# Edge groups of a graph layer: straight-line code on four engines turned into hardware loops

## The edit

In TensorE's, ScalarE's and VectorE's code the eight `BOTH` bodies become one written out (`it` = 0) and a hardware loop over 1 to 7, and the `NONE` bodies become a loop over 9 to 11; `REST` and `END` stay written out. SyncE does the same with its loop over 1 to 6, since body 7 leaves one load of weights out. In the loops `it` is a register: the values of waits and the places of indexed operands are worked out by register instructions. `turns` yields 0 and then the loop's register, so tests on `it` are made by identity.

```diff
         def groups(eng, body):
-            for it in range(NEXP):
+            for it in turns(eng, NEXP):
                 body(it, BOTH)
             body(NEXP, REST)
-            for it in range(NEXP + 1, GROUPS // 2 - 1):
+            with eng.Fori(NEXP + 1, GROUPS // 2 - 1) as it:
                 body(it, NONE)
             body(GROUPS // 2 - 1, END)
...
             if weights == BOTH:
-                return not (it == FIRST and k == 0)
+                return not (it is FIRST and k == 0)
...
-                            if part == PARTS - 1 and weights == BOTH and (k == 0 or it < LAST):
+                            if part == PARTS - 1 and weights == BOTH and (k == 0 or it is not LAST):
                                 load_weights(it + k, 1 - k)
...
-                        if weights in (BOTH, REST) and k == 0 and it > FIRST:
+                        if weights in (BOTH, REST) and k == 0 and it is not FIRST:
                             store_w2(it)
...
-                groups(sp, body)
+                for it in turns(sp, LAST):
+                    body(it, BOTH)
+                body(LAST, BOTH)
+                body(NEXP, REST)
+                with sp.Fori(NEXP + 1, GROUPS // 2 - 1) as it:
+                    body(it, NONE)
+                body(GROUPS // 2 - 1, END)
...
-                        mine = () if it == FIRST and k == 0 else \
+                        mine = () if it is FIRST and k == 0 else \
                             MANY_SLOTS if weights in (NONE, END) else FEW_SLOTS
```

## The computation

```python
def reference(x, src, dst, edge_weight1, ...):     # x 3125x256, 53125 edges sorted by dst
    x = x + _L0_gnn_ref(_layernorm(x), edge_weight1, src, dst, ...)
    x = x + _L0_ffn_ref(_layernorm(x)[None], ...)[0]
    return x

def _L0_gnn_ref(feat, weight, src, dst, W_pool, b_pool, W_self, b_self, W_neigh, b_neigh):
    h = jax.nn.relu(feat @ W_pool.T + b_pool)
    m = h[src] * weight
    neigh = jax.ops.segment_max(m, dst, num_segments=n)
    deg = jax.ops.segment_sum(jnp.ones((src.shape[0],)), dst, num_segments=n)
    neigh = jnp.where((deg > 0)[:, None], neigh, 0)
    return feat @ W_self.T + b_self + (neigh @ W_neigh.T + b_neigh)

def _L0_ffn_ref(x, Wg, bg, W1, b1, W2, b2):
    top_w, top_i = jax.lax.top_k(xf @ Wg + bg, 2)
    w_dense = jnp.sum(one_hot(top_i, E) * softmax(top_w)[..., None], axis=1)
    for e in range(E):
        h = jax.nn.gelu(xf @ W1[e] + b1[e], approximate=False)
        out = out + w_dense[:, e:e + 1] * (h @ W2[e] + b2[e])
```

## The kernel as it stood

| | |
|---|---|
| time, median of 3 (lowest to highest) | 1084.37 us (1083.43 to 1084.54) |
| profiled execution | 1084.54 us, span 1082.8 us |
| busy TensorE / VectorE / ScalarE / GpSimd | 712.5 / 711.6 / 489.9 / 644.3 us |
| gathers of edge rows (L611) on GpSimd | x383, first start 61.0 us, last 597.6 us |
| granted TensorE clock, 60 to 600 us | 0.50 |
| instruction queues q8 and q14 | 0.29 and 0.28 MB |

### Its profile

The page is one execution under the profiler, slowest core; times in us unless marked ns, Lnnn a source line. Parts: engine busy times, 40 slices in busy tenths (PEclk is TensorE's granted clock), DMA queues, the critical chain, the costliest instruction groups (busy, mean ns, idle before and its releaser), DMA issues. The chain is left out here.

```text
span 1082.8 us, 17186 instructions
## 1 busy us (share of the span) xinstructions
PE 712.5 (66%) x4059; PEld 470.4 (43%) x4060; DVE 711.6 (66%) x2014; ACT 489.9 (45%) x1030; POOL 644.3 (59%) x583
## 2 busy tenths in 40 slices
PE   3933444344435344576665397179999999999995
PEld 2621222222212222233332275147777777777773
DVE  3776877877879678666766477935555555555553
ACT  2534444544544355444544143235554545554552
POOL 6767777777777777777777441224443443344342
PEclk9955555555555555555555599579999999999998
DMA  8877688788877876766676384922222222222210
GB/s 248 286 245 239 220 288 296 232 270 280 279 262 242 300 269 231 241 220 226 225 226 222 108 275 156 355 72 39 37 37 41 37 42 44 40 40 44 38 15 1
DMA packets 80146, 188.59 MB, mean 174 GB/s; under 512 B 14283, under 2 KB 44962, under 8 KB 77790
## 3 DMA queue, kind: packets, MB, share of 16 engines
q1 hardware_dynamic: 45772, 114.00, 29.4%
q0 software_dynamic: 32272, 71.54, 25.9%
q10 hardware_dynamic: 2050, 2.49, 0.7%
HBM read 105.30 MB, written 84.57 MB: 175 GB/s over the span
## 5 line engine op out<-in xcount | busy, mean ns | idle before, releaser
L611 POOL DMA_INDIRECT arena<-h_rows,arena x383 | 421.1, 1099 | 122.1 <-issue 82.6
L754 ACT ACTIVATE arena<-arena 128x256 f32<-128x256 f32 x416 | 194.5, 501 | 217.1 <-DMA arena<-h_rows,arena 215.0
L1014 DVE SCALAR_TENSOR_TENSOR arena<-arena 128x256 f32<-128x256 f32 x416 | 198.5, 477 | 139.0 <-ACT arena L754 137.9
L1430 POOL DMA_INDIRECT xs<-ffn_in,q_tok x56 | 58.5, 1045 | 189.4 <-ACT xs L1513 188.2
L1607 PE MATMUL ps<-arena,xs 128*128 x1344 | 156.2, 273 | 2.4 <-DVE xs L1545 2.4
L1583 PE MATMUL ps<-arena,xs 128*128 x672 | 156.6, 383 | 0.9 <-DVE xs L1526 0.9
L1607 PEld LDWEIGHTS ps<-arena,xs 128*128 128x128 f16 x1344 | 130.3, 98 | 32.0 <-issue 7.8
L1545 DVE SCALAR_TENSOR_TENSOR xs<-ps,sh,xs 128x512 f16<-128x512 f32 x112 | 78.9, 746 | 88.1 <-ACT xs L1506 88.1
L1497 ACT ACTIVATE xs<-xs 128x512 f32<-128x512 f32 x112 | 70.6, 630 | 102.6 <-DVE xs L1536 101.1
L1025 DVE TENSOR_SCALAR arena<-arena 128x128 bf16<-128x128 bf16 x416 | 111.8, 269 | 0.0
L1437 POOL DMA_INDIRECT out_dram<-xs,q_tok x56 | 88.6, 1583 | 33.1 <-ACT xs L1513 17.1
(11 more groups left out here) (250 smaller groups left out, 1057.3 us busy)
## 6 DMA issues: line engine op xcount, KB each, us to landing
running_max<-arena SPq DMA_DIRECT2D x104, 512.0 KB, 3.8
arena<-in_L_ffn_W_dram SPq DMA_DIRECT2D x16, 1024.0 KB, 6.4
w_parts<-arena SPq DMA_DIRECT2D x8, 1024.0 KB, 10.3
arena<-h_rows,arena POOLq DMA_INDIRECT x383, 3.7
arena<-w_parts SPq DMA_DIRECT2D x5, 1024.0 KB, 7.6
arena<-in_L_ffn_b_dram SPq DMA_DIRECT2D x1, 4096.0 KB, 14.6
early_columns<-arena SPq DMA_DIRECT2D x4, 896.0 KB, 5.0
ffn_in<-arena SPq DMA_DIRECT2D x1, 3300.0 KB, 12.0
```

The lines of the kernel that those rows point to most:

```text
L611: pool.indirect_dma_start(gath[:, s, :], None, h_dram, bass.IndirectOffsetOnAxis(index, 0), bounds_check=last_h, oob_is_err=False)\
L754: act.activation(run[:, k, s, :], gath[:, s, :], ACT.Copy, scale=col(w_e, g * G + s)).then_inc(s_scaled, 1)
L1014: dve.scalar_tensor_tensor(out=run[:, k, s, :], in0=before, scalar=col(flag, g * G + s), in1=run[:, k, s, :], op0=ALU.add, op1=ALU.max).th ...
```

## Measured

New time over old: 1.0084, so slower.

| | before | after |
|---|---|---|
| time, median (lowest to highest) | 1083.90 us (1082.53 to 1086.90, 6 runs) | 1093.38 us (1090.23 to 1097.79, 6 runs) |
| span of the profiled execution | 1082.8 us | 1089.8 us |
| first and last gather of edge rows start | 61.0 and 597.6 us | 60.8 and 604.7 us |

The ratio is 1.0084 (95% interval 1.0058 to 1.0108): slower by 0.84%. Of the 7.0 us by which the spans differ, 7.1 are there when the last gather starts, so all of it arises in the stage of the edge groups.

The account below looks back on a forecast made before the run. The prediction took GpSimd's gathers of edge rows to bound the stage, with VectorE having least room. Its terms summed to 0 us on GpSimd's path, perhaps 2 us either way, giving 1085 us, range 1080 to 1097.

Parts of the forecast that it names:

- likeliest case: Whole kernel: 1085 us, with a chance of 0.48 for a time within 0.2% of the kernel before.
- GpSimd sets the pace: Stage gathering edge rows: GpSimd's 1137 ns gathers, 0.30 us apart, bound it; 1.39 us per slot during weight conversion, 1.32 later.
- Register arithmetic hides behind running operations: VectorE's added register work stays under its operations and in 10.3 us free, as in the later expert stage's loop.
- the rival that was named for the slower side: VectorE's short operations leave 0.1 us bare on each of 61 per group: about 1107 us; chance of slower 0.35.
- A jump back costs nothing that matters: New loops: no term for closing them; GpSimd's gathers stay 0.30 us apart even when its hardware loop closes.
- Fetching instructions gives next to nothing: Instruction fetch: it moved 0.57 MB of 188.59 MB, so dropping it gains next to nothing.
- 10.3 us of 50 are free on VectorE, so a delay is absorbed: VectorE during weight conversion: busy 39.72 us in 50, so the additions fit in the 10.3 us free.
- The sum of 0 us on GpSimd's path: Net effect on GpSimd's gathers: 0 us, perhaps 2 us either way from how VectorE's operations fall beside them.

## Review

### Why the prediction held in range but missed in its likeliest case

The main cause: at each of the six jumps back of VectorE's loop over the groups with weight work, VectorE stood 7.4 to 8.5 us waiting for its own instructions, 47 us in all, because of where that loop of 277 instructions lay in its program. The delay reached GpSimd, which paces the stage. With VectorE's code moved on by three instructions and all loops kept, the kernel took 1084.67 us, ratio 1.0002 (0.9990 to 1.0014) to the kernel before; the change as made gave 1093.38 us, ratio 1.0084. With VectorE alone in loops the ratio was 1.0077, with all engines but VectorE in loops 0.9984. That the place of the loop decides is shown by these runs. Why it does is read from them: the stall's break between the loop's third and fourth instructions, and its end once three more stood ahead of the loop, fit a loop that began three instructions ahead of the end of one block of code and so reached into three blocks.

Point by point:

- **GpSimd sets the pace.** Right. The span grew by 7.0 us and the start of its last gather moved by 7.1 us. Its idle time before gathers went from 122.1 to 139.1 us, 16.2 us of that at the index copy, and its busy time fell from 421.1 to 412.5 us, since gathers took 1077 ns on average and no longer 1099 ns. Half of what was lost at the copy came back so. Why they were shorter is open: with VectorE's code alone written out, and so without a stall, they took 1086 ns. Two figures of the working were off and change nothing: 1137 ns and 0.30 us make 1.44 us, while the 1.39 us are those of one stretch, 200 to 250 us, with gathers of 1093 ns; and a group has 15 gathers, not 16, and took 21.5 us, not 22.2.
- **Register arithmetic hides behind running operations.** Right. With the loop moved on by three, five or ten instructions VectorE does all that arithmetic, and the ratios are 1.0002, 1.0024 (the only one whose interval, 1.0009 to 1.0039, leaves out 1) and 1.0010, so at most a few tenths of a per cent are left for it; against the kernel with VectorE's code alone written out (0.9984) it is 0.2 to 0.4%, which no run divides further. At the jump back, operations follow each other without a gap (155.84, 156.50 and 156.82 us). So the rival that was named for the slower side, bare registers at 1107 us, did not come, though the chance of 0.35 for slower covered the outcome.
- **A jump back costs nothing that matters.** This step failed: the sum had no term for it, and each of VectorE's six jumps back cost 7.4 to 8.5 us. It was read from GpSimd's loop, which closes with 0.30 us between gathers, and only the missed rival left "some time at each loop's end". But a pass of GpSimd's two loops is 94 and 88 instructions in the trace, one of VectorE's loop 277. ScalarE's new loop over the same bodies is about 90 and SyncE's 60. VectorE's other new loop, of 236 and over bodies 9 to 11, closed with 0.3 us. Length alone doesn't decide either: the 277 closed without a stall once it was moved by three. The Trainium skill, page "Runtime: NRT & Kernel Launch", section "Instruction fetch mechanics", says that a branch out of the window of two 256-instruction blocks stalls on a fetch; the runs agree, with 2.15 and 5.49 us at the first jump back and none when the loop had moved.
- **Fetching instructions gives next to nothing.** Right as bandwidth, wrong as what fetching can cost. Both queues together moved 0.57 MB before and 0.65 MB after, of 188.68 MB. Counted by megabytes that is nothing; but 0.24 MB of it, 5 packets at each of the six jumps, came with the stalls: that queue moved 54 packets as the change was made and 24 with the loop moved.
- **10.3 us of 50 are free on VectorE, so a delay is absorbed.** Right as throughput, incomplete as order. VectorE made up each stall, but two small things of its early slots are waited for at once: the copy of the next group's indices, which GpSimd needs, and the normalised tile, which holds up ScalarE through TensorE. With the change GpSimd's wait for the copy rose from 1.8 to 18.0 us, and ScalarE's wait for TensorE's tile from 38.2 to 81.6 us. With the index copy moved ahead of the jump, GpSimd's wait for it fell to 0.6 us, yet the ratio was still 1.0064, and its waits for ScalarE rose from 31.1 to 48.2 us.

The sum of 0 us on GpSimd's path was therefore short of one term, six stalls of VectorE of 7.4 to 8.5 us each, of which 7.0 us (by the two spans) to 9.5 us (by the two medians) reached the end. The range of 1080 to 1097 us held it by its width, since nothing in the working gave this term a size; the likeliest case, 1085 us, is what the same loops give when they lie elsewhere.

### What to carry to other kernels

Before code is rolled into a loop, count the loop's instructions on each engine, those on registers and semaphores included. One fetch block is 256 instructions by the Trainium skill's page "Runtime: NRT & Kernel Launch", section "Instruction fetch mechanics". VectorE's loop of 277 was the only one here over the groups that was longer, and its place in the program decided whether each jump back was free or cost 7.4 to 8.5 us; the shorter ones, of about 50 to 236 instructions, closed without such a stall. That other loops of over 256 do the same is to be expected and was not tested. In the trace such a stall reads as idle time "issue" on one engine at the first operations of an iteration, with more packets on the instruction queue; a few cheap instructions ahead of the loop show in one run whether it is that, as three did here. Where it can't be avoided, look at what other engines take from the first operations of the iteration, and expect more than one such thread.

### What was not expected of the hardware

- The first jump back of a 277-instruction loop on VectorE cost 2.15 and 5.49 us, in two parts with one operation between; with the code one instruction longer it cost 8.01 us in one part; with three more, nothing.
- Each such jump fetched 5 packets, 40 KB. 277 instructions are about 18 KB by the Trainium skill's page "Runtime: NRT & Kernel Launch", section "Instruction fetch mechanics", which has 256 in 16 KiB. At all six jumps VectorE's first pause ended 1.8 to 2.0 us after the second packet started, and its second pause 1.7 to 1.8 us after the third.
- Gathers issued by GpSimd took 1077 ns on average in the changed kernel and 1099 ns before. Over all kernels it was 1075 to 1090 ns in the three whose VectorE stalled and 1086 to 1103 ns in the five whose VectorE did not, so whether the stalls shorten the gathers is open.
